# Graph layer with gathered and scattered edge rows: index tables built in group 0, first loads reordered, and the rings of gathered rows doubled

## The chip, the cores and the metric

The kernel runs on one core of one Trainium2 chip. The metric is the device time of one execution in microseconds (us). The engines are named as the profile names them: PE is TensorE (PEld its weight loads), DVE is VectorE, ACT is ScalarE, POOL is GpSimd and SP is SyncE, which here only issues transfers. A DMA is a transfer by the 16 DMA engines.

## The reference, cut to what matters

```python
# x (100000, 128), src and dst (25000,), dst sorted; edge_attr (25000, 64); all float32
h = jnp.maximum(_layernorm(x, axis=-1), 0.0)
m_in = jnp.concatenate([h[src], edge_attr], axis=1)
messages = jax.nn.relu(m_in @ msg_w1 + msg_b1) @ msg_w2 + msg_b2
aggregated = jax.ops.segment_sum(messages, dst, num_segments=100000)
u_in = jnp.concatenate([h, aggregated], axis=1)
out = x + jax.nn.relu(u_in @ upd_w1 + upd_b1) @ upd_w2 + upd_b2
```

Each node row is normalised, goes through a two-layer update and is added to itself. A node at which edges end also gets the sum of their messages ahead of the update. There are four times as many nodes as edges, so most nodes have no edge.

## The kernel before, in words

The work is cut into 49 groups. Group g holds 2048 nodes (16 tiles of 128 rows, in the buffer `xin`, one 1 MB load) and 512 edges (4 tiles). First every node is updated as if it had no edge, and its row is stored to `out_dram`. For the edges the kernel gathers the rows of their sources into `xs` and of their ends into `xd`, forms messages, sums them along the sorted edges with a scan (`run`, line 875), updates the end rows with that sum, and scatters these rows over the rows in `out_dram`.

All orders are written out by hand: each engine has one program, and semaphores hold it where it needs another's result. What matters here:

- POOL issues the gathers (line 499: 4 DMAs for `xs`, 4 for `xd` of a group) and the scatters (line 504: 4 DMAs of a group). At step g it gathers group g + 2, then scatters group g - 1. A gather into a buffer waits until that buffer's last use is over; there are 4 buffers of each kind. The first scatter waits for tables of row numbers, `out_idx` and `row_idx`, which are made in group 1 (`end_rows` and `scatter_tables`, DVE lines 818 to 842, and eight small PE instructions of lines 935 and 1026).
- The rows of groups 0 and 1 are gathered with a small table, `first_idx` (line 403), that is made from the first 1024 entries of `src` and `dst` (`raw`, lines 276 to 278). All later ones use `in_idx`.
- DVE, in group g, takes the statistics of group g + 1 (line 687: 16 node tiles, 4 of `xs`, 4 of `xd`), which need those gathers landed, forms the variance (up to `st_v`, line 718), runs the scan of group g (line 875), and then goes on with `st_r`, the reciprocal of the root (line 724), up to `shift` (line 748), normalises node tiles and adds results to `xin`.
- ACT takes the square root between `st_v` and `st_r` (`root`, line 588). It normalises the other tiles and evacuates PSUM: `evac_u(g, k)` (line 616) writes `uT` for quarter k of the nodes, and waits for PE's product of that quarter, `update(g, k)` (line 949). PE's program runs, per group, from the output product of quarter 3 (line 962) over the next group's first products to the message product that the scan reads (lines 1014 to 1018) and on to `update(g, 2)`.
- SP issues the loads and stores of everything else. The first node tile is loaded by ACT (line 577); those of groups 1 and 2 by SP, before the row that marks equal neighbours (`mrow`, line 786) is stored and loaded back as `mask`.

Of the kernel before, what the change touches and what calls it, by code (L numbers as in the profile page):

```python
# [6 lines left out]
def bass_preln_gnn(  # L7
# [50 lines left out]
    AHEAD = 2  # L58
    assert 2 * DE == P and C == 4 and T == 16 and 8 < TV < 12
    assert G == -(-EDGES // GE) and LAST % R == 0  # L60
# [19 lines left out]
    with ctx:  # L80
# [41 lines left out]
        xs = [sb(f"xs{s}", [P, C, D]) for s in range(R)]  # L122
        xd = [sb(f"xd{s}", [P, C, D]) for s in range(R)]
# [53 lines left out]
        s_src = [sem(f"s_src{s}") for s in range(R)]  # L177
        s_store = [sem(f"s_store{s}") for s in range(R)]
        s_keep = [sem(f"s_keep{s}") for s in range(R)]
        s_scat = [sem(f"s_scat{s}") for s in range(R)]  # L180
# [51 lines left out]
        def filled(i, k, slots):  # L232

            return (R // slots) * i + k // slots + 1

        def landed(g):

            return 2 * C * 16 * (g // R + 1) - (C * 16 if g % R == 0 else 0)
# [21 lines left out]
        def _(sp):  # L260
# [19 lines left out]
            load_keys(dst)  # L280
            load_src(src)
# [61 lines left out]
            def step(i, k):  # L343
                g = R * i + k
                static = isinstance(g, int)
                if not static or g > 0:
                    keep_rows(g - 1, (k - 1) % R)
                if not static or g + 3 <= LAST:
                    if not static or g > 0:
                        sp.wait_ge(s_store[(k - 1) % R], 16 * filled(i, k - 1, R))  # L350
                    load_x(NODE_LAST if static and g + 3 == LAST else (g + 3) * GN, (k + 3) % R)
# [8 lines left out]
            def last_step():  # L360
# [3 lines left out]
                keep_rows(LAST - 1, last_before)  # L364
# [5 lines left out]

            for k in range(R):
                step(0, k)
            with sp.Fori(1, LAST // R - 1) as i:
                for k in range(R):
                    step(i, k)
            for k in range(R):
                step(LAST // R - 1, k)
            last_step()
            for k in range(R):
                sp.wait_ge(s_keep[k], 16 * (LAST // R))  # L380
# [4 lines left out]
        def _(pool):  # L385
# [111 lines left out]
            def gather(n, t, g):  # L497
                for c in range(C):
                    pool.indirect_dma_start(t[:, c, :], None, x,  # L499
                                            bass.IndirectOffsetOnAxis(in_idx[:, g, n, c:c + 1], 0)).then_inc(s_src[g % R], 16)  # L500

            def scatter(g, table):
                for c in range(C):
                    pool.indirect_dma_start(out, bass.IndirectOffsetOnAxis(table[:, g, c:c + 1], 0), xd[g % R][:, c, :], None,  # L504
                                            bounds_check=NODES - 1, oob_is_err=False).then_inc(s_scat[g % R], 16)

            pool.wait_ge(s_in_idx, 2)

            for g in range(G):
                n, old = g + AHEAD, g + AHEAD - R  # L510
                if n < G:
                    if old >= 0:
                        pool.wait_ge(s_ye, 2 * old + 1)
                    gather(0, xs[n % R], n)
                    if old >= 0:
                        pool.wait_ge(s_scat[n % R], 16 * C * (old // R + 1))
                        pool.wait_ge(s_keep[n % R], 16 * (old // R + 1))
                    gather(1, xd[n % R], n)
# [8 lines left out]
            for k in range(R):  # L527
                pool.wait_ge(s_scat[k], 16 * C * (LAST // R))

            with pool.If(late != 0):  # L530
                pool.wait_ge(s_store[LAST % R], 16 * (LAST // R + Q))
                for k in range(R):
                    pool.wait_ge(s_keep[k], 16 * (LAST // R))
# [14 lines left out]
            pool.wait_ge(s_scat[LAST % R], 16 * C * (LAST // R + 1))  # L548
# [3 lines left out]
        def _(act):  # L552
# [15 lines left out]
            def norm_edges(s, r, js):  # L568

                for j in js:  # L570
                    t, tile, k = (xs[r], ys, j) if j < C else (xd[r], yd, j - C)
# [512 lines left out]
```

## Time and profile before

| | |
|---|---|
| median of 3 runs | 802.09 us (801.16 to 802.75) |
| profiled execution, its own time | 805.23 us |
| its span from first to last instruction | 803.4 us |
| mean granted TensorE clock | 0.988 of full speed |
| busy: PE, DVE, ACT, POOL | 745.4, 733.7, 665.3, 574.6 us |

The span leaves out 1.83 us that lie before the first and after the last instruction. A busy engine is one with an instruction in work; issuing and waiting do not count, and the spans on POOL are rough, so that POOL's 574.6 us say little about how much time is left on it.

### The profile page before, as it was taken

What the parts mean: (1) busy time and instruction counts of PE and PEld (TensorE: products, weight loads), DVE (VectorE), ACT (ScalarE), POOL (GpSimd) and SP (SyncE); (2) the same over time, 40 slices, a digit from 0 to 9 for tenths busy, and PEclk for the clock granted to TensorE, in tenths of its full rate; (3) what the DMA queues carried; (4) which work ended last, traced back from release to release, by engine and by line L of the source; (5) the groups of instructions that cost most, each with busy time, mean ns of one, the idle gap of its engine ahead of it and who ended that gap; (6) DMA issues with size and microseconds to landing.
All of it is one profiled execution on the core that took longest, in us unless ns stands there. A gap on an engine that the chain in (4) does not pass through costs nothing.

```text
span 803.4 us, 15333 instructions
## 1 busy us (share of the span) xinstructions
PE 745.4 (93%) x4193; PEld 548.1 (68%) x4242; DVE 733.7 (91%) x2687; ACT 665.3 (83%) x1480; POOL 574.6 (72%) x599
## 2 busy tenths in 40 slices
PE   1789999999999999999999999999999989999982
PEld 1467777777767767777766766777777667777662
DVE  4899999999989989999999999999999989999861
ACT  2678989989888978998988888898889879898871
POOL 5726777777777777777777777777777777777732
PEclk9999999999999999999999999999999999999997
DMA  7344666665666656666567666657657665766421
GB/s 233 122 164 163 228 207 213 240 228 193 235 236 196 220 205 232 193 246 235 190 235 242 196 218 225 228 193 251 226 191 247 234 195 212 247 217 204 173 98 57
DMA packets 75262, 166.01 MB, mean 207 GB/s; under 512 B 39404, under 2 KB 46852, under 8 KB 62764
## 3 DMA queue, kind: packets, MB, share of 16 engines
q1 hardware_dynamic: 54780, 127.48, 44.8%
q0 software_dynamic: 18816, 36.12, 15.3%
q10 hardware_dynamic: 1584, 1.44, 0.7%
q8 instruction: 35, 0.57, 0.3%
q14 instruction: 47, 0.39, 0.1%
HBM read 90.59 MB, written 76.86 MB: 208 GB/s over the span
## 4 chain that ended last, share of the span: by engine, by line
POOL 56%; issue 30%; PE 6%; DVE 3%; DMA 3%; POOLq 0%; ACT 0%; SPq 0%; DVEq 0%
POOL out_dram L504 21%; POOL xs L499 18%; POOL xd L499 16%; PE bO L962 2%; PE bP L949 1%; PE bT L940 1%; POOL xs L403 1%; DMA xd<-in_x_dram,first_idx 1%; DMA xd<-in_x_dram,in_idx 1%; POOL xd L403 1%; DMA run<-in_dst_dram 1%; DVE xin L850 0%; DVE y L757 0%; POOLq L504 0%; DVE st L687 0%
## 5 line engine op out<-in xcount | busy, mean ns | idle before, releaser
L504 POOL DMA_INDIRECT out_dram<-xd,row_idx x192 | 191.1, 995 | 86.2 <-issue 74.0
L499 POOL DMA_INDIRECT xs<-in_x_dram,in_idx x188 | 183.1, 974 | 57.3 <-issue 56.4
L499 POOL DMA_INDIRECT xd<-in_x_dram,in_idx x188 | 179.9, 957 | 58.9 <-issue 56.1
L962 PEld LDWEIGHTS bO<-U,uT 128*128 128x128 f32 x1568 | 196.1, 193 | 27.9 <-issue 27.4
L962 PE MATMUL bO<-U,uT 128*128 128x128 f32 x1568 | 210.7, 278 | 0.9
L949 PE MATMUL bP<-hT,U1a 128*128 128x512 f32 x392 | 206.4, 608 | 0.9
L559 ACT ACTIVATE y<-xin,shift,rstd 128x128 f32<-128x128 f32 x344 | 158.9, 491 | 0.0
L687 DVE BATCH_NORM_STATS2 st<-xin 128x6 f32<-128x128 f32 x784 | 155.8, 274 | 0.0
L616 ACT ACTIVATE uT<-bP,c 128x512 f32<-128x512 f32 x196 | 133.4, 681 | 23.3 <-PE bP L949 23.3
L940 PE MATMUL bT<-ident,y 128*128 128x128 f32 x784 | 121.3, 278 | 27.5 <-ACT y L559 16.5
L850 DVE TENSOR_TENSOR xin<-bO,xin 128x512 f32<-128x512 f32 x196 | 133.0, 679 | 9.3 <-PE bO L962 9.3
L757 DVE TENSOR_SCALAR y<-xin,mean,rstd 128x128 f32<-128x128 f32 x440 | 129.2, 356 | 5.9 <-DVE rstd L737 0.9
L940 PEld LDWEIGHTS bT<-ident,y 128*128 128x128 f32 x784 | 90.9, 142 | 60.3 <-ACT y L559 37.8
L554 ACT ACTIVATE hT<-bT 128x512 f32<-128x512 f32 x196 | 115.2, 588 | 7.8 <-PE bT L940 7.8
L572 ACT ACTIVATE ys<-xs,shift,rstd 128x128 f32<-128x128 f32 x196 | 80.8, 482 | 31.4 <-DVE shift L748 31.4
L949 PEld LDWEIGHTS bP<-hT,U1a 128*128 128x128 f32 x392 | 67.6, 193 | 53.7 <-issue 53.1
L754 DVE COPY bO<-c 128x512 f32<-128x512 f32 x146 | 101.1, 692 | 1.7
L572 ACT ACTIVATE yd<-xd,shift,rstd 128x128 f32<-128x128 f32 x196 | 85.5, 490 | 0.0
L687 DVE BATCH_NORM_STATS2 st<-xs 128x6 f32<-128x128 f32 x196 | 42.1, 276 | 25.1 <-DMA xd<-in_x_dram,in_idx 18.9
L875 DVE TENSOR_TENSOR_SCAN run<-mask,run,bM 128x512 f32<-128x512 bf16 x49 | 62.2, 1269 | 0.5 <-PE bM L1018 0.5
L962 PEld LDWEIGHTS bE<-U,ueT 128*128 128x128 f32 x392 | 51.5, 191 | 1.8
L1016 PE MATMUL bM<-zT,V 128*128 128x512 f32 x98 | 50.0, 592 | 2.6
(109 smaller groups left out, 886.0 us busy)
## 6 DMA issues: line engine op xcount, KB each, us to landing
xin<-in_x_dram SPq DMA_DIRECT2D x48, 1024.0 KB
out_dram<-xin SPq DMA_DIRECT2D x48, 1024.0 KB, 4.2
erow_dram<-xd SPq DMA_DIRECT2D x48, 256.0 KB
ea<-in_edge_attr_dram SPq DMA_DIRECT2D x49, 128.0 KB, 3.1
mask<-mask_dram SPq DMA_DIRECT2D x49, 128.0 KB, 3.3
out_dram<-xd,row_idx POOLq DMA_INDIRECT x192
xs<-in_x_dram,in_idx POOLq DMA_INDIRECT x188
xd<-in_x_dram,in_idx POOLq DMA_INDIRECT x188
```

What stands on the lines that cost most here:

```text
L499: pool.indirect_dma_start(t[:, c, :], None, x, bass.IndirectOffsetOnAxis(in_idx[:, g, n, c:c + 1], 0)).then_inc(s_src[g % R], 16)
L504: pool.indirect_dma_start(out, bass.IndirectOffsetOnAxis(table[:, g, c:c + 1], 0), xd[g % R][:, c, :], None, bounds_check=NODES - 1, oob_i ...
L554: return nc.scalar.activation(o, i, ACT.Relu, scale=SQD)
L559: last = nc.scalar.activation(y[s][:, j, :], xin[r][:, j, :], ACT.Identity, scale=rstd[s][:, j:j + 1], bias=shift[s][:, j:j + 1])
L572: last = nc.scalar.activation(tile[s][:, k, :], t[:, k, :], ACT.Identity, scale=rstd[s][:, T + j:T + j + 1], bias=shift[s][:, T + j:T + j ...
L616: nc.scalar.activation(uT[k][:, :, :].rearrange("d c p -> d (c p)"), bP[0][:, :], ACT.Relu, bias=c1[:, 0:1]).then_inc(a_u, 1)
L687: last = nc.vector.bn_stats(st[:, j, :], t[:, k, :])
L757: return V_.tensor_scalar(y[s][:, k, :], xin[r][:, k, :], mean[s][:, k:k + 1], rstd[s][:, k:k + 1], ALU.subtract, ALU.mult)
L850: V_.tensor_tensor(out=o, in0=bO[q % 2][:, :], in1=o, op=ALU.add).then_inc(v_out, 1)
L940: last = nc.tensor.transpose(bank[:, k * P:(k + 1) * P], t, ident[:, :])
L949: mm(bP[0][:, :], U1a[:, :], h[:, :], start=True, stop=True).then_inc(p_pre, 1)
L962: last = mm(bank[:, c * D:(c + 1) * D], u[:, c, :], U2[:, :], start=False, stop=c == 3, skip_group_check=seeded)
```

## The change

It has five parts. (1) The gathered rows get 8 buffers each, and POOL gathers group g + 4 at step g. (2) The tables for the scatter are made in group 0: the DVE part `end_rows` moves ahead of group 0 and loses a reduction, PE's part moves to group 0, and the two copies move from DVE to ACT. (3) ACT's square root for group g + 2 moves behind the last node tile and `evac_u(g, 2)`. (4) The load of the first node tile moves from ACT's queue to SP's, behind the sorted keys; those of groups 1 and 2 wait until the first gathered rows have landed. (5) `mrow` is made by ACT from the opposite comparison (1 minus it).

```diff
+    RE, EDGE_AHEAD = 8, 4
-        xs = [sb(f"xs{s}", [P, C, D]) for s in range(R)]
-        xd = [sb(f"xd{s}", [P, C, D]) for s in range(R)]
+        xs = [sb(f"xs{s}", [P, C, D]) for s in range(RE)]
+        xd = [sb(f"xd{s}", [P, C, D]) for s in range(RE)]
...
             load_keys(dst)
+            load_x(0, 0)
             load_src(src)
...
             load_attr(0, 0)
-            load_x(GN, 1)
             load_attr(GE, 1)
-            load_x(2 * GN, 2)
-
             sp.wait_ge(s_mrow, 1)
             sp.dma_start(mask_dram, mrow[:, :]).then_inc(s_mstore, 16)
+            sp.wait_ge(s_xs0, C * 16)
+            load_x(GN, 1)
             sp.wait_ge(s_mstore, 16)
             load_mask(0, 0)
             load_mask(1, 1)
+            sp.wait_ge(s_src[0], landed(0))
+            load_x(2 * GN, 2)
...
+            for n in range(AHEAD, EDGE_AHEAD):
+                gather(0, xs[n], n)
+                gather(1, xd[n], n)
             for g in range(G):
-                n, old = g + AHEAD, g + AHEAD - R
+                n, old = g + EDGE_AHEAD, g + EDGE_AHEAD - RE
...
+            act.wait_ge(s_firsts, 1)
+            nc.scalar.activation(mrow[:, :], first, ACT.Copy, scale=-1.0, bias=1.0).then_inc(s_mrow, 1)
             root(0, slice(0, T + C))
...
-                if more:
-                    root(g + 2)
                 norm_tiles(s, k % R, range(T - 1, T))
                 evac_u(g, 2)
+                if more:
+                    root(g + 2)
+                if g == 0:
+                    act.wait_ge(s_idx_ps, 1)
+                    act.wait_ge(s_skip, 1)
+                    act.wait_ge(s_late_flag, 1)
+                    nc.scalar.activation(out_idx[:, :, :].rearrange("p g c -> p c g"),
+                                         bE[:, 0:C * G].rearrange("p (c g) -> p c g", c=C), ACT.Copy).then_inc(s_idx, 1)
+                    nc.scalar.activation(row_idx[:, :, :].rearrange("p g c -> p c g"),
+                                         bE[:, 0:C * G].rearrange("p (c g) -> p c g", c=C), ACT.Identity,
+                                         bias=skip[:, 0:1]).then_inc(s_idx, 1)
...
-            V_.tensor_tensor(out=mrow[:, :], in0=d_cur, in1=d_prev, op=ALU.is_equal).then_inc(s_mrow, 1)
...
-                V_.tensor_scalar(bad, df, bound[:, 0:1], None, ALU.is_ge).then_inc(s_idc, 1)
-                dve.wait_ge(s_idc, 6)
-                V_.reduce_sum(bad_sum[:, 1:2], bad, axis=AX.X).then_inc(s_bad, 1)
+            V_.tensor_scalar(bad_sum[:, 1:2], d_cur[:, GE - 1:GE], bound[:, 0:1], None, ALU.is_ge).then_inc(s_bad, 1)
...
-                if g == 0:
-                    end_rows()
-                if g == 1:
-                    scatter_tables()
...
-                if g == 1:
-                    pe.wait_ge(v_oute, 1)
+                if g == 0:
+                    pe.wait_ge(s_starts, 1)
                     pe.wait_ge(s_idf, 1)
                     index_columns(wf, bE).then_inc(s_idx_ps, 1)
```

On ACT, in every group but the first and the last, around the root. Here `y` is the last node tile, `uT` is `evac_u(g, 2)`, and `hT` the scaled relu that `update(g, 3)` on PE reads. Before:

```order
56 L559 ACTIVATE y<-xin,shift,rstd 128x128
57 L647 ACTIVATE bO<-c 128x512
58 L588 ACTIVATE st_root<-st_v 128x24
59 L559 ACTIVATE y<-xin,shift,rstd 128x128
60 L616 ACTIVATE uT<-bP,c 128x512
61 L554 ACTIVATE hT<-bT 128x512
```

And now:

```order
57 L566 ACTIVATE y<-xin,shift,rstd 128x128
58 L656 ACTIVATE bO<-c 128x512
59 L566 ACTIVATE y<-xin,shift,rstd 128x128
60 L625 ACTIVATE uT<-bP,c 128x512
61 L595 ACTIVATE st_root<-st_v 128x24
62 L561 ACTIVATE hT<-bT 128x512
```

The root has moved from ahead of the last tile to behind `uT`, and so behind the wait for `update(g, 2)`.

On POOL, from the first gather with `in_idx` (row 14 and following are the 16 gathers with `first_idx`, alike in both). Before:

```order
650 L499 DMA xs<-in_x_dram,in_idx 128x128 x4
651 L499 DMA xd<-in_x_dram,in_idx 128x128 x4
652 L499 DMA xs<-in_x_dram,in_idx 128x128 x4
653 L499 DMA xd<-in_x_dram,in_idx 128x128 x4
654 L522 TENSOR_LOAD flags
655 L504 DMA out_dram<-xd,row_idx 100000x128 x4
656 L499 DMA xs<-in_x_dram,in_idx 128x128 x4
```

And now:

```order
650 L503 DMA xs<-in_x_dram,in_idx 128x128 x4
651 L503 DMA xd<-in_x_dram,in_idx 128x128 x4
652 L503 DMA xs<-in_x_dram,in_idx 128x128 x4
653 L503 DMA xd<-in_x_dram,in_idx 128x128 x4
654 L503 DMA xs<-in_x_dram,in_idx 128x128 x4
655 L503 DMA xd<-in_x_dram,in_idx 128x128 x4
656 L503 DMA xs<-in_x_dram,in_idx 128x128 x4
657 L503 DMA xd<-in_x_dram,in_idx 128x128 x4
658 L529 TENSOR_LOAD flags
659 L508 DMA out_dram<-xd,row_idx 100000x128 x4
660 L503 DMA xs<-in_x_dram,in_idx 128x128 x4
```

Four groups of gathers now stand ahead of the first scatter where two stood; after that each scatter is followed by one group of gathers as before.

On DVE, the end of the part ahead of group 0 as it is now; `c_hi` to `bias_parts` and the statistics of line 706 were there before, one behind the other:

```order
45 L832 COPY bias_parts<-c_mid 1x256
46 L834 CAST bias_parts<-c_rest 1x256
47 L836 TENSOR_TENSOR flat<-flat 49x512
48 L837 TENSOR_SCALAR bound<-gidx 49x1
49 L838 TENSOR_SCALAR lastg<-gidx 49x1
50 L840 TENSOR_SCALAR bound<-bound,lastg 49x1
51 L842 SCALAR_TENSOR_TENSOR flat<-flat 49x512
52 L845 TENSOR_SCALAR bad_sum<-flat,bound 49x1
53 L706 BN_STATS st<-xin 128x6 x16
```

Six instructions have come in between; before they stood, with a 49x512 comparison and a reduction more, in the middle of group 0.

## Rows read from the trace of the kernel before

**Rows 1.** The page's chain that ended last: share of the span by engine.

```profile
POOL 56%; issue 30%; PE 6%; DVE 3%; DMA 3%; POOLq 0%; ACT 0%; SPq 0%; DVEq 0%
```

**Rows 2.** Timeline of POOL, scatters of groups 0 and 1: start, duration, instruction [idle before].

```profile
63.83 1.02 POOL L504 DMA_INDIRECT out_dram<-xd,row_idx  x1 [16.18 <-issue]
...
79.11 1.02 POOL L504 DMA_INDIRECT out_dram<-xd,row_idx  x1 [0.30 <-issue]
```

**Rows 3.** Line 841: its duration in ns, and who waited for it (us, times).

```profile
L841 DVE TENSOR_SCALAR row_idx<-bE,skip x1: 565/565/565, 62.0 to 62.0; 128x196 int32<-128x196 f32 x1
...
  POOL out_dram L504: 16.2, 1
```

**Rows 4.** Waits of all engines: waiter, releaser, us in total, times, longest.

```profile
DVE st L687 <- DMA xd<-in_x_dram,in_idx: 18.9, 14, 3.4
```

**Rows 5.** Timeline of DVE in group 5, from its scan to the next.

```profile
118.15 1.27 DVE L875 TENSOR_TENSOR_SCAN run<-mask,run,bM 128x512 f32<-128x512 bf16 x1
119.34 0.27 DVE L724 RECIPROCAL st_r<-st_root 128x24 f32<-128x24 f32 x1
...
120.96 0.28 DVE L748 SCALAR_TENSOR_TENSOR shift<-mean,rstd 128x24 f32<-128x24 f32 x1
...
133.07 1.27 DVE L875 TENSOR_TENSOR_SCAN run<-mask,run,bM 128x512 f32<-128x512 bf16 x1
```

**Rows 6.** Timeline of ACT in the same stretch.

```profile
118.92 0.69 ACT L616 ACTIVATE uT<-bP,c 128x512 f32<-128x512 f32 x1 [0.64 <-PE bP L949]
119.50 0.59 ACT L554 ACTIVATE hT<-bT 128x512 f32<-128x512 f32 x1
...
121.29 1.65 ACT L572 ACTIVATE ys<-xs,shift,rstd 128x128 f32<-128x128 f32 x4 [0.58 <-DVE shift L748]
122.84 0.67 ACT L616 ACTIVATE uT<-bP,c 128x512 f32<-128x512 f32 x1
...
133.91 0.69 ACT L616 ACTIVATE uT<-bP,c 128x512 f32<-128x512 f32 x1 [0.72 <-PE bP L949]
```

**Rows 7.** Groups by line: instruction, count, busy us, mean ns of one, idle before.

```profile
L748 DVE SCALAR_TENSOR_TENSOR shift<-mean,rstd 128x24 f32<-128x24 f32 (+2 forms) x50 | 9.3, 186 | 0.1
```

**Rows 8.** Timeline of all engines ahead of group 0.

```profile
5.69 0.21 DVE L678 CAST run<-run 16x128 f32<-16x128 int32 x1 [3.73 <-DMA run<-in_dst_dram]
...
11.49 0.94 POOL L403 DMA_INDIRECT xs<-in_x_dram,first_idx  x1 [0.30 <-issue]
...
17.93 0.88 DVE L687 BATCH_NORM_STATS2 st<-xs 128x6 f32<-128x128 f32 x4 [5.37 <-DMA xs<-in_x_dram,first_idx]
...
19.64 0.22 ACT L588 ACTIVATE st_root<-st_v 128x20 f32<-128x20 f32 x1 [4.94 <-DVE st_v L718]
19.89 0.28 DVE L724 RECIPROCAL st_r<-st_root 128x20 f32<-128x20 f32 x1 [0.28 <-ACT st_root L588]
...
23.11 0.68 DVE L786 TENSOR_TENSOR mrow<-flat 49x512 bf16<-49x512 int32 x1
...
34.23 0.87 DVE L687 BATCH_NORM_STATS2 st<-xs 128x6 f32<-128x128 f32 x4 [0.76 <-DMA xd<-in_x_dram,first_idx]
```

**Rows 9.** DMA issues: count, median us from issue to landing.

```profile
xs<-in_x_dram,first_idx POOLq DMA_INDIRECT x8, 4.6
```

**Rows 10.** Timeline of DVE in group 0: first of `end_rows`, and the instruction after it.

```profile
42.30 0.67 DVE L820 TENSOR_TENSOR flat<-flat 49x512 f32<-49x512 int32 x1
...
44.98 1.48 DVE L757 TENSOR_SCALAR y<-xin,mean,rstd 128x128 f32<-128x128 f32 x5
```

**Rows 11.** Timeline of DVE: the scans of groups 2 and 48.

```profile
73.10 1.27 DVE L875 TENSOR_TENSOR_SCAN run<-mask,run,bM 128x512 f32<-128x512 bf16 x1
...
782.00 1.28 DVE L875 TENSOR_TENSOR_SCAN run<-mask,run,bM 128x512 f32<-128x512 bf16 x1 [0.51 <-PE bM L1018]
```

**Rows 12.** Stretches: length, each engine's busy us (instructions), PEclk, DMA share, GB/s.

```profile
46.10:49.51 3.41, 3.38 (x10) 2.23 (x11) 3.41 (x10) 0.87 (x2) 1.25 (x2) 0.50 0.32 119
...
766.31:769.73 3.42, 3.33 (x13) 2.95 (x14) 3.21 (x12) 2.34 (x6) 0.66 (x1) 0.50 0.07 28
```

More of the change, by code:

```diff
@@ L176, in bass_preln_gnn @@
         s_mask = [sem(f"s_mask{s}") for s in range(2)]
-        s_src = [sem(f"s_src{s}") for s in range(R)]
+        s_src = [sem(f"s_src{s}") for s in range(RE)]
         s_store = [sem(f"s_store{s}") for s in range(R)]
-        s_keep = [sem(f"s_keep{s}") for s in range(R)]
-        s_scat = [sem(f"s_scat{s}") for s in range(R)]
+        s_keep = [sem(f"s_keep{s}") for s in range(RE)]
+        s_scat = [sem(f"s_scat{s}") for s in range(RE)]
         s_late, s_back = sem("s_late"), sem("s_back")
@@ L369, in last_step @@
                                  xin[k][:, 4 * q:4 * q + 4, :]).then_inc(s_store[k], 16)
-            for k in range(R):
[L372 to L380, printed above, removed]
+            for k in range(RE):
+                step(0, k)
+            with sp.Fori(1, LAST // RE - 1) as i:
+                for k in range(RE):
+                    step(i, k)
+            for k in range(RE):
+                step(LAST // RE - 1, k)
+            last_step()
+            for k in range(RE):
+                sp.wait_ge(s_keep[k], 16 * (LAST // RE))
+            for k in range(R):
                 sp.wait_ge(s_store[k], 16 * (LAST // R + Q * (k == 0)))
@@ L526, in _ @@
                     scatter(g - 1, row_idx)
-            for k in range(R):
-                pool.wait_ge(s_scat[k], 16 * C * (LAST // R))
+            for k in range(RE):
+                pool.wait_ge(s_scat[k], 16 * C * (LAST // RE))
             with pool.If(late != 0):
                 pool.wait_ge(s_store[LAST % R], 16 * (LAST // R + Q))
-                for k in range(R):
-                    pool.wait_ge(s_keep[k], 16 * (LAST // R))
+                for k in range(RE):
+                    pool.wait_ge(s_keep[k], 16 * (LAST // RE))
                 with pool.Fori(0, LAST) as g:
@@ L566, in norm_tiles, with norm_edges @@
                         last.then_inc(s_y3, 1)
-            def norm_edges(s, r, js):
+            def norm_edges(g, js):
+                s = g % 2
                 for j in js:
-                    t, tile, k = (xs[r], ys, j) if j < C else (xd[r], yd, j - C)
+                    t, tile, k = (xs[g % RE], ys, j) if j < C else (xd[g % RE], yd, j - C)
                     last = nc.scalar.activation(tile[s][:, k, :], t[:, k, :], ACT.Identity,
@@ L607, in _ @@
             act.wait_ge(s_ln, LN)
-            norm_edges(0, 0, range(C))
+            norm_edges(0, range(C))
             act.wait_ge(p_hT, 1)
@@ L647, in group @@
                     nc.scalar.activation(quad_of(bO[1]), c2_quad, ACT.Copy).then_inc(a_seed, 1)
+                norm_tiles(s, k % R, range(T - 1, T))
+                evac_u(g, 2)
                 if more:
                     root(g + 2)
-                norm_tiles(s, k % R, range(T - 1, T))
-                evac_u(g, 2)
+                if g == 0:
[7 more added lines that the diff above has]
+                                         bias=skip[:, 0:1]).then_inc(s_idx, 1)
                 act.wait_ge(p_hT, Q * g + 4)
@@ L833, in scatter_tables @@
-            def scatter_tables():
-                dve.wait_ge(s_idx_ps, 1)
-                V_.tensor_copy(out_idx[:, :, :].rearrange("p g c -> p c g"),
-                               bE[:, 0:C * G].rearrange("p (c g) -> p c g", c=C)).then_inc(s_idx, 1)
+            V_.tensor_tensor(out=same_next, in0=d_cur, in1=d_next, op=ALU.is_equal).then_inc(s_idc, 1)
+            V_.tensor_scalar(bound[:, :], gidx[:, :], float(GN), float(GN), ALU.mult, ALU.add).then_inc(s_idc, 1)
+            V_.tensor_scalar(lastg[:, :], gidx[:, :], float(LAST), float(FAR), ALU.is_equal, ALU.mult).then_inc(s_idc, 1)
@@ new lines, in _ @@
+            dve.wait_ge(s_idc, 4)
+            V_.tensor_scalar(bound[:, :], bound[:, :], float(NODE_LAST), lastg[:, 0:1], ALU.min, ALU.add).then_inc(s_idc, 1)
+            dve.wait_ge(s_ends, 2)
+            V_.scalar_tensor_tensor(out=wf, in0=same_next, scalar=float(FAR), in1=df,
+                                    op0=ALU.mult, op1=ALU.add).then_inc(s_idf, 1)
+            dve.wait_ge(s_idc, 5)
+            V_.tensor_scalar(bad_sum[:, 1:2], d_cur[:, GE - 1:GE], bound[:, 0:1], None, ALU.is_ge).then_inc(s_bad, 1)
```

74 lines of the change are left out of this document (31 added, 43 removed).

## The prediction

> **What bounds the kernel now.** The page's chain that ended last comes first: over half of it is POOL, and nearly all the rest is issue [rows 1]. POOL's timeline shows what that is. From the first scatter on, POOL never stops: scatter 0 begins at 63.83 us, scatter 1 at 79.11, and the 12 DMAs between follow each other with 0.30 us of issue [rows 2]. So a group costs POOL 15.28 us, 1.27 per DMA, though its records are only about 1 us long; the 0.30 is part of the cost and not idle time.
>
> Before that first scatter POOL stood still for 16.18 us, and the views of line 841 say for what: for `row_idx`, made in group 1 [rows 2, 3]. POOL never gets that time back, because DVE is faster: its scans of groups 5 and 6 lie 14.92 us apart, with no wait between them [rows 5]. So DVE catches up with POOL again and again, and its list of waits shows the result, 18.9 us in 14 waits for gathered rows [rows 4]. Over the whole kernel the groups take (782.00 - 73.10) / 46 = 15.41 us from scan 2 to scan 48 [rows 11], which is POOL's pace plus the jitter of those waits. The reader is to see two paces close together: POOL's 15.3 and the compute engines' 14.9.
>
> **The parts of the change that free POOL.** The tables now come in group 0, ahead of anything that POOL needs them for: by POOL's order four groups of gathers (two of them new in that place) stand before the first scatter, so the 16.18 us go. That is not the whole lead: each group's gathers now go ahead of two more groups of scatters (4 DMAs, about 5.2 us each), and POOL starts about 2.3 us sooner (below). Together each gather comes about 16.2 + 10.4 + 2.3 = 28.9 us earlier than now, and needs no wait for a ring of 8. DVE waits for gathers at most 3.4 us today [rows 4], so unless the compute engines gain more than about 29 us over the kernel, they don't meet POOL again. If nothing else changed, the groups would then run at 14.92.
>
> **The root's move takes most of it back.** In an undisturbed group, ACT runs its root in idle time: after it and the last tile it still waits 0.64 to 0.72 us for PE's `update(g, 2)` before `uT` [rows 6]. DVE needs the root right after the scan. Now the root stands behind that wait, and a loop closes through four engines. Its length, from rows of group 5:
> - DVE, `st_r` start to `shift` end: 119.34 to 120.96, and 0.19 for the mean `shift` (0.28 in this group): 1.81 [rows 5, 7].
> - to ACT's `ys` at 121.29: 0.05; from there to the end of `evac_u(g, 3)`, 122.84 + 0.67 = 123.51: 2.22 [rows 6].
> - from there PE works without a gap to speak of through the next group's products up to `update(g+1, 2)`; ACT's `uT` starts at 133.91: 10.40 [rows 6].
> - now new: ACT's next instruction starts 0.58 after such a `uT` (118.92 to 119.50) [rows 6], and the root takes 0.25 from its start to DVE's start (19.64 to 19.89) [rows 8].
>
> The sum is 1.81 + 0.05 + 2.22 + 10.40 + 0.58 + 0.25 = 15.31 us, or 15.40 with this group's own `shift`. DVE alone needs 14.92, so it now waits about 0.4 us in each group ahead of `st_r`. PE's other entry, `hT` behind the root, comes later by the root's length at most, 0.22 [rows 8]. That branch joins the loop at PE's output of quarter 3, which waits for `evac_u(g, 3)` and so for the 1.81 of DVE that the other branch takes meanwhile; so I cost it at nothing. Without that cover it would add up to 0.22 per group. I take 15.3 us for a group: the lower end is 14.92 (the wait is hidden after all), the upper 15.6 (15.40 with `hT`'s delay). That is about POOL's pace; the rings and the tables therefore gain far less per group than the waits of today suggest. Against the 15.41 of today it is 46 x 0.11 = 5 us from scan 2 to scan 48.
>
> **The start.** DVE's first long wait is 5.37 us for the first four gathers, to 17.93 [rows 8]. Two loads of 1 MB now wait for these gathers and no longer run beside them. The node tile's load also leaves its place ahead of the index load, for which DVE waits 3.73 us today [rows 8]; that wait can shrink by 0 to 3.7, and I take 2.3. The fourth gather is then issued at 11.49 - 2.3 = 9.2. With today's median landing, 4.6 after issue [rows 9], which has the loads beside it, it lands at 13.8 at the latest. DVE without the wait would be there at 17.93 - 5.37 = 12.56, a little later because its own node tile now loads later, behind the keys. I take 12.9 (12.6 to 13.9), so 5.0 us are gained. ACT gives 0.2 of them back: `mrow` now stands on ACT between `first` and the first root, with a table load behind it, so the first root starts slightly after `st_v` is ready. DVE without `mrow` gains 0.6 (its 0.68 less overlap) [rows 8], and the next gathers, for `xd`, may land 0.4 late because the load for group 1 now falls on them. `end_rows` comes forward: 44.98 - 42.30 = 2.68 us today [rows 10], without its comparison and reduction about 1.75. Gains so far 5.0 - 0.2 + 0.6 - 0.4 = 5.0, less 1.75, plus the 0.76 that DVE waits at 34.23 [rows 8], less 0.4 for what the two late loads may do there: the statistics of 34.23 start at about 30.6, 3.6 us sooner.
>
> From there to scan 2 it is 73.10 - 34.23 = 38.9 us today [rows 8, 11]. `end_rows` leaves (-2.68), so do the tables on DVE (two conversions like the 0.565 us one, -1.0) [rows 3], and about 2.1 us of waits in groups 0 and 1, for PE above all, which are what two groups of 14.92 and these parts leave over and which the late tables bring. New are two small DVE instructions in group 0 (+0.3), the two copies that ACT now makes ahead of `hT`, which hold PE and through it DVE (+0.8), and the loop's extra 0.4 in group 1. That makes 38.9 - 5.8 + 1.5 = 34.6. So scan 2 is at 30.6 + 34.6 = 65.2, 7.9 us sooner; the range of the start is 5 to 10.
>
> **The sum.** Scan 48 at 65.2 + 46 x 15.3 = 769.0 instead of 782.00, 13.0 us sooner. What follows, group 48, the last stores and scatter 48, is not changed, and POOL has run out of gathers by then. The profiled execution has 805.23 us, so the changed one 792.2; the median of the runs shown is 3.14 below the profiled one, which gives 789.1 us.
>
> **The rivals.**
> - *The root costs nothing and POOL is free* (12%). It would need PE to run ahead of DVE by 0.4 us in each group. For it: PE has some small gaps. Against it: `uT` waits for PE in the undisturbed group [rows 6], and PE's stretch is full. It gives 14.92 for a group: scan 48 at 64.8 + 46 x 14.92 = 751, 31 us sooner, about 771.
> - *The pace stays* (9%): the loop is 15.4 to 15.5, or POOL's 15.28 plus waits still rules in the late groups, so that only the start is gained: 793 to 800.
> - *TensorE's clock falls* (7%, ends on the other side). Three times ahead of the last scatters the granted clock was 0.50, 1.2 GHz instead of 2.4, for 3.41 us [rows 12]. One of the three lies in group 0, so the 14 waits for gathers [rows 4] brought it at most twice. A stretch at half the clock costs up to 1.7 us on the loop. The gain of 13 us is gone after eight such stretches; one in each of 46 groups would cost 78 us and give 867. A wait of 0.4 us per group speaks against it. [...]
> - The rest (72%) is the forecast, 784 to 796 by itself: 15.2 to 15.4 for a group, and the start's range.
>
> **How the numbers follow.** The likeliest is 789. A range of 776 to 799 holds the forecast and most of the case that the pace stays, and leaves out the fast rival and the fall of the clock. 0.2% (1.6 us) is about what a measurement of this kernel can tell from no change. Faster than 800.5: the forecast, the fast rival and most of the third, 0.90; the same 0.04; slower, the clock or a loop over 15.58, from where the gain of the start is spent, 0.06.
>
> **What would show it.** Right: POOL has no wait of 16 us ahead of the first scatter, DVE's waits for `xs` and `xd` after group 1 are near nothing, and in their place stands a wait of DVE for ACT's `st_root` ahead of `st_r`, some 0.4 us in nearly each of 47 groups, with ACT waiting for PE ahead of `uT` about as long as it idles today for `st_v` and `uT` together; scans 15.3 apart; the first statistics of `xs` near 12.9. Wrong: scans 14.9 apart with no such wait (the fast rival); waits for gathered rows still on DVE's list (POOL rules); stretches of 0.50 in the granted clock in most groups. It would also be wrong if the first gathers still land near 17, because what held them was not the two loads.

## The result, and the profile after

| | before | changed |
|---|---|---|
| median, range, runs | 802.26 us (801.16 to 804.23, 7) | 799.39 us (798.27 to 799.71, 7) |
| ratio of the times, 95% interval | | 0.9958 (0.9946 to 0.997) |
| profiled execution: own time, span | 805.23, 803.4 us | 799.39, 797.6 us |
| scans of groups 0, 1, 2 and 48 begin at | 37.63, 56.28, 73.10, 782.00 us | 34.02, 52.58, 68.32, 773.28 us |
| from the scan of group 48 to the end of the span | 21.4 us | 24.3 us |

The change makes the kernel 0.4% faster. The forecast was 789.1 us with a range of 776 to 799; the median lies 10 us above the one and 0.4 us above the other.

The page's chain that ended last has turned round. Where POOL and issue held most of it [rows 1], it is now PE's and ACT's work:

```profile
PE 85%; ACT 7%; DVE 2%; issue 2%; DMA 1%; POOL 0%; ACTq 0%; POOLq 0%; DVEq 0%
```

The list of waits (waiter, releaser, us in total, times, longest) says the same. No wait of DVE for gathered rows is left in it [rows 4], and the 16 us of POOL for `row_idx` are gone [rows 3]. In their place DVE waits for the root in each group:

```profile
ACT uT L625 <- PE bP L956: 52.2, 50, 1.7
...
POOL out_dram L508 <- DMA out_dram<-xin: 33.8, 6, 12.6
DVE st_r L743 <- ACT st_root L595: 18.7, 49, 1.8
...
PE bP L956 <- ACT hT L561: 3.9, 1, 3.9
```

POOL now even stands still for stored rows, 33.8 us in six waits, so it has time to spare. The loop that the prediction summed can be walked in the timeline of DVE in group 5, from its scan to the next:

```profile
114.28 1.27 DVE L884 TENSOR_TENSOR_SCAN run<-mask,run,bM 128x512 f32<-128x512 bf16 x1
115.89 0.30 DVE L743 RECIPROCAL st_r<-st_root 128x24 f32<-128x24 f32 x1 [0.34 <-ACT st_root L595]
...
117.54 0.17 DVE L767 SCALAR_TENSOR_TENSOR shift<-mean,rstd 128x24 f32<-128x24 f32 x1
129.60 1.27 DVE L884 TENSOR_TENSOR_SCAN run<-mask,run,bM 128x512 f32<-128x512 bf16 x1
```

and of ACT in the same stretch:

```profile
115.05 0.69 ACT L625 ACTIVATE uT<-bP,c 128x512 f32<-128x512 f32 x1 [1.03 <-PE bP L956]
115.64 0.21 ACT L595 ACTIVATE st_root<-st_v 128x24 f32<-128x24 f32 x1
115.75 0.59 ACT L561 ACTIVATE hT<-bT 128x512 f32<-128x512 f32 x1
...
117.75 1.65 ACT L580 ACTIVATE ys<-xs,shift,rstd 128x128 f32<-128x128 f32 x4 [0.80 <-DVE shift L767]
119.30 0.67 ACT L625 ACTIVATE uT<-bP,c 128x512 f32<-128x512 f32 x1
...
130.37 0.69 ACT L625 ACTIVATE uT<-bP,c 128x512 f32<-128x512 f32 x1 [1.04 <-PE bP L956]
```

From `st_r` to the end of `shift` 1.82 us, to `ys` 0.04, to the end of `evac_u(g, 3)` 2.22, to the next `uT` behind PE 10.40, and from there to DVE's next `st_r` 0.84 (115.05 to 115.89): 15.32 us. Groups 2 to 47 take (773.28 - 68.32) / 46 = 15.325 us each. Before, `uT` waited for PE 35 times [rows 6], while DVE waited for the root only twice in the whole kernel; now the root stands behind that wait. In the kernel before:

```profile
ACT uT L616 <- PE bP L949: 23.3, 35, 1.0
...
DVE st_r L724 <- ACT st_root L588: 1.1, 2, 0.8
```

### The profile page after: what moved, and what is told of

Same layout as the page of the kernel before. It is cut to its first block, busy times and chain, and to the rows that moved or that the text cites. A ratio compares the mean times of both kernels' runs of the same rounds, so it can differ in the third digit from the quotient of the medians.

```text
span 797.6 us, 15252 instructions
## 1 busy us (share of the span) xinstructions
PE 751.0 (94%) x4242; PEld 550.5 (69%) x4242; DVE 732.8 (92%) x2683; ACT 662.6 (83%) x1483; POOL 572.6 (72%) x599
## 4 chain that ended last, share of the span: by engine, by line
PE 85%; ACT 7%; DVE 2%; issue 2%; DMA 1%; POOL 0%; ACTq 0%; POOLq 0%; DVEq 0%
PE bP L956 22%; PE bO L969 19%; PE bT L947 14%; PE bE L969 5%; PE bP L1006 5%; PE bM L1025 5%; PE bP L1009 5%; PE bM L1023 5%; ACT uT L625 3%; ACT hT L561 2%; PE bM L947 1%; PE bM L1021 1%; PE bE L963 1%; DMA b<-in_L_gnn_msg_b_dram 1%; DVE st L706 1%
## 5 line engine op out<-in xcount | busy, mean ns | idle before, releaser
L503 POOL DMA_INDIRECT xd<-in_x_dram,in_idx x188 | 177.6, 945 | 57.3 <-issue 57.3
L969 PE MATMUL bE<-U,ueT 128*128 128x128 f32 x392 | 52.2, 276 | 0.0
L1006 PE MATMUL bP<-eaT,W1b 128*128 128x256 f32 x196 | 50.4, 380 | 0.0
```

The costliest lines, as they stand in the source:

```text
L503: pool.indirect_dma_start(t[:, c, :], None, x, bass.IndirectOffsetOnAxis(in_idx[:, g, n, c:c + 1], 0)).then_inc(s_src[g % RE], 16)
L969: last = mm(bank[:, c * D:(c + 1) * D], u[:, c, :], U2[:, :], start=False, stop=c == 3, skip_group_check=seeded)
```

## Experiments

In what was expected of them, "the version with the early root" and the like are kernels of this section; "the time" is a median where rounds were run, and one execution otherwise. Ratios are to the kernel before in the same session, with 95% intervals.

### What the root's place costs

The first kernel is the changed one with the root back ahead of the last tile.

```diff
+                if more:
+                    root(g + 2)
                 norm_tiles(s, k % R, range(T - 1, T))
                 evac_u(g, 2)
-                if more:
-                    root(g + 2)
```

> The changed kernel with ACT's root back ahead of the last node tile, all else as changed. Loop theory: the root behind evac_u(g, 2) is what makes a group 15.32 us; without it DVE's undisturbed 14.92 to 14.95 us returns, the wait of DVE for st_root (18.7 us in 49) goes, scan 48 comes at about 755 instead of 773.3, and the time is about 781 us (778 to 785). Rival, POOL theory: 15.28 us for 12 DMAs on POOL is the bound in any case, so scans stay 15.3 apart, DVE waits for gathered rows again and the time stays at 797 to 801 us.

Measured: 778.28 us (777.38 to 780.04, 5 runs), ratio 0.9694 (0.9678 to 0.9709). Its scans of groups 5 and 6 and its list of waits:

```profile
109.90 1.27 DVE L884 TENSOR_TENSOR_SCAN run<-mask,run,bM 128x512 f32<-128x512 bf16 x1
...
124.79 1.27 DVE L884 TENSOR_TENSOR_SCAN run<-mask,run,bM 128x512 f32<-128x512 bf16 x1
```

```profile
ACT st_root L595 <- DVE st_v L737: 13.2, 42, 4.4
...
DVE st_r L743 <- ACT st_root L595: 3.3, 2, 1.8
```

Groups take 14.89 us here, (751.09 - 65.15) / 46 = 14.91 in the mean, and the root waits for DVE, not DVE for the root. The scan of group 48 comes at 751.09 us, earlier than the 755 that were expected, since group 0 did not lose what it lost in the changed kernel (a later section). So one part of the change, the one that moved a 0.2 us instruction by two places on ACT, costs 21 us, and the others together gain 25 (the ratio of 0.9694 on some 803). The second kernel asks which of the two places it is. Against the first kernel the root goes one place further back; the second kernel also has the copies of group 0 where a later section puts them.

```diff
+                norm_tiles(s, k % R, range(T - 1, T))
                 if more:
                     root(g + 2)
-                norm_tiles(s, k % R, range(T - 1, T))
                 evac_u(g, 2)
```

> The version with the early root and the copies behind ueT (777.7 us), with the root one place later: behind the last node tile, but ahead of evac_u(g, 2). Loop theory: what costs is the wait for PE's update(g, 2); a root ahead of it still falls into ACT's idle time of 0.6 us there, groups stay at 14.9 us, and the time is 777 to 778.5 us. Rival: it is the later place on ACT as such, half a microsecond behind st_v for the tile, and groups take 15.1 us or more, 786 us and up.

Measured: 776.98 us (776.61 to 778.37, 4 runs), ratio 0.9669 (0.9645 to 0.9693). Groups take (752.10 - 66.07) / 46 = 14.91 us, and DVE's wait for the root, which the changed kernel had in every group, is down to two:

```profile
DVE st_r L743 <- ACT st_root L595: 3.7, 2, 2.2
```

Behind the tile but ahead of `evac_u(g, 2)` the root costs nothing: the wait for PE's `update(g, 2)` is the link that closes the loop. The third kernel makes the same move alone, in the kernel before.

> The kernel before with only ACT's root moved behind evac_u(g, 2). Loop theory: the loop of 15.3 us for a group now lies beside POOL's 15.28 us, so groups take 15.35 to 15.5 us, DVE waits for st_root in most groups and hardly for gathered rows, and the time is the same or up to 4 us more: 801 to 806. Rival: the loop needs another part of the change, the root costs nothing here, DVE's waits stay at the gathered rows and the time is within 0.2% of before.

Measured: 802.15 us (800.55 to 803.7, 12 runs) against 803.36 (17 runs), ratio 0.9983 (0.9971 to 0.9995). The loop is there without the rest of the change:

```profile
DVE st_r L724 <- ACT st_root L588: 14.9, 49, 0.8
```

DVE's waits for rows gathered with `in_idx` [rows 4] have left the list, and groups take (779.66 - 74.10) / 46 = 15.34 us instead of 15.41. So the root's move alone loses nothing, since POOL's 15.28 us lay beside it. That a group even gets 0.07 us shorter neither theory had said (the loop theory had 15.35 to 15.5); we read it as jitter that leaves the meeting of the two paces, but no run separates that. The time fits both theories; the waits decide for the loop.

### What the rings are worth

Rings of 4 and gathers two groups ahead, first in the changed kernel, then with the early root as well.

```diff
-    RE, EDGE_AHEAD = 8, 4
+    RE, EDGE_AHEAD = 4, 2
```

> The changed kernel with 4 buffers of each gathered kind and gathers two groups ahead, as before the change; the early tables, the loads and the late root stay. Loop theory: with 15.32 us for a group POOL's 15.28 us is never late, so the doubled rings are worth nothing here: 799 us, within 1.6 us of the changed kernel, and no wait of DVE for gathered rows. Rival: the short rings bring waits of DVE for gathered rows back, 15.4 us for a group, some 4 us more: 803. On the tail: if POOL's last instruction (8.9 us after its work is over, 6.0 before the change) depends on the depth of the rings, it is 6 us here and the kernel gains up to 2.9 us by that alone.

Measured: 796.2 us (796.05 to 797.93, 5 runs), ratio 0.9913 (0.9899 to 0.9927): some 3 us faster than with rings of 8. Groups take 15.36 us, no wait of DVE for gathered rows is listed, and from the scan of group 48 to the end it is 21.4 us again. Beside a loop of 15.3 us the longer rings free DVE from no wait, and they cost 2.9 us at the end.

> The changed kernel with the root back in its old place and 4 buffers of each gathered kind, gathers two groups ahead; only the early tables and the reordered loads are left of the change. POOL's lead theory: the tables of group 0 alone let POOL start its scatters some 16 us sooner, DVE needs about 0.35 us per group less than POOL's 15.28 us, 16 us over 46 groups, so the lead lasts nearly to the end: 14.95 to 15.05 us for a group, 780 to 786 us. Rival: POOL's pace binds without the rings, waits of DVE for gathered rows appear by the middle, 15.2 to 15.4 us for a group, 793 to 801 us.

Measured: 786.78 us (785.6 to 790.56, 5 runs), ratio 0.9807 (0.9785 to 0.9829), 0.8 us past the lead theory's range. Groups take 15.16 us in the mean from scan 2 to scan 48, not 14.95 to 15.05. In its list of waits the gathers are back:

```profile
DVE st L706 <- DMA xd<-in_x_dram,in_idx: 9.6, 9, 2.6
```

The first of these nine waits ends at 436 us, so the lead lasts over half of the kernel and not nearly to its end; there the rival was right, though not in its price of 793 us and more. Scan 48 comes at 762.69 us, 11.6 later than with rings of 8, of which the tail gives 2.9 back. So the rings are worth 8.5 us at 14.9 us for a group. The third kernel asks whether by their lead or by fewer waits for buffers: 8 buffers, gathers two ahead, early root.

> The changed kernel with the root in its old place, 8 buffers, but gathers only two groups ahead. If POOL's last instruction depends on buffers or semaphores it is 8.89 us; if on how far ahead the gathers go, 5.95. On the rings: what rings of 8 gave with the early root (778.3 against 786.8 us with rings of 4) is the lead of two groups more or the freedom from waits for buffers. Lead theory: the lead of POOL is spent as with rings of 4, 11 us of waits for gathered rows in the second half, about 787 to 789 us. Rival: the waits for buffers of rings of 4 were what cost; then 778.

Measured: 788.22 us, and DVE waits 10.0 us in 10 waits for gathered rows. It is the lead: in this one execution more buffers without more lead gain nothing.

### The 3 us of group 0

The two copies of the tables on ACT moved from ahead of `hT` to behind `ueT`, in the changed kernel and then with the early root.

```diff
-                if g == 0:
-                    act.wait_ge(s_idx_ps, 1)
...
                 relu_scaled(hT[1][:, :], bT[1][:, :]).then_inc(a_hT, 1)
                 act.wait_ge(v_run, g + 1)
                 nc.scalar.activation(ueT[:, :, :].rearrange("d c p -> d (c p)"), run[s][:, :], ACT.Relu,
                                      bias=c1[:, 0:1]).then_inc(a_ue, 1)
+                if g == 0:
+                    act.wait_ge(s_idx_ps, 1)
...
```

> The changed kernel, late root and all, with ACT's two table copies of group 0 moved from ahead of hT to behind ueT. Theory: the 3 us that group 0 lost (18.55 us from scan 0 to scan 1, against 15.66 with the root in its old place) come from PE's wait of 3.90 us for hT, which the copies cause, and from the half clock of 6.83 us that follows it. With the copies away PE waits about 2 us, the clock stays at 1.00, scan 0 to 1 takes 15.5 to 16 us, and the time is 796.5 us (796 to 797). Rival: the late root alone is what delays hT and brings the half clock; then scan 0 to 1 still takes over 18 us and the time is 799.

Measured: 797.35 us (796.16 to 797.78, 6 runs), ratio 0.9929 (0.9912 to 0.9945). The stretch in question in the changed kernel (length, then busy us of PE, PEld, DVE, ACT and POOL with their instructions, PEclk, DMA share, GB/s):

```profile
34.00:36.00 2.00, 0.00 (x0) 0.00 (x0) 1.93 (x7) 0.50 (x2) 1.70 (x2) 1.00 0.22 66
...
38.00:40.00 2.00, 2.00 (x8) 1.48 (x7) 1.97 (x7) 1.90 (x5) 1.45 (x2) 0.50 0.42 104
40.00:42.00 2.00, 2.00 (x11) 1.84 (x9) 0.86 (x2) 0.89 (x3) 1.64 (x2) 0.50 0.26 68
```

and in this one:

```profile
34.00:36.00 2.00, 1.24 (x5) 0.80 (x6) 1.97 (x5) 0.92 (x3) 1.39 (x3) 1.00 0.13 43
...
38.00:40.00 2.00, 1.93 (x14) 1.73 (x15) 1.97 (x6) 2.00 (x6) 1.39 (x3) 1.00 0.54 143
40.00:42.00 2.00, 2.00 (x16) 1.76 (x16) 2.00 (x6) 2.00 (x7) 1.70 (x2) 1.00 0.26 74
```

PE's wait for `hT` falls from 3.90 to 0.93 us, the clock stays full, and scan 0 to scan 1 takes 14.99 instead of 18.55 us. From scan 0 to scan 2 it is 30.69 us instead of 34.30, and scan 2 comes at 65.07 us. Not all of that is left at the end: both the medians and the two profiled executions differ by 2.0 us, and the time is 0.35 us over the range expected. Of what is lost on the way, 1.1 us lie between scans 2 and 48, where groups take 15.35 us in the mean, a good part of them 15.4; what lengthens these, the run doesn't show.

> The changed kernel with the root back in its old place and the two copies of group 0 behind ueT. The clock did not fall in group 0 there, so only PE's wait for hT of 3.7 us is to be had: if it is on the path, scan 0 to 1 goes from 15.66 to about 14.9 and the time from 778.3 to 777.5 us; rival: DVE sets that stretch and nothing is gained, 778.3. A stretch of half clock elsewhere in the first groups would make it 780 to 781.

Measured: 777.7 us (776.86 to 778.24, 5 runs), ratio 0.9689 (0.9672 to 0.9706). Scan 0 to scan 1 took 14.95 us against 15.66 in the profiles, as expected; the 0.6 us of the medians are within their spread. (The 3.7 us of the expectation are two standstills of PE in root_old, 2.41 us for the last tile and 1.22 for `hT`; the clock stayed full behind them.) So it takes the copies and the late root together to bring the 3.90 us and the half clock.

### The start

With early root and late copies, first the loads of node tiles 1 and 2 back ahead of the mask, waiting for nothing:

```diff
             load_attr(0, 0)
+            load_x(GN, 1)
             load_attr(GE, 1)
+            load_x(2 * GN, 2)
...
-            sp.wait_ge(s_xs0, C * 16)
-            load_x(GN, 1)
...
-            sp.wait_ge(s_src[0], landed(0))
-            load_x(2 * GN, 2)
```

> The version with the root in its old place and the copies behind ueT (777.7 us), with the loads of the node tiles of groups 1 and 2 back ahead of the mask, waiting for nothing, as before the change; the first tile stays on SP. Theory: beside two loads of 1 MB the first gathers land 6.4 us after their issue instead of 3.9, DVE's first statistics of gathered rows start at about 15 us instead of 12.5, and the kernel is 2 to 2.5 us slower: 780. Rival: what brought them forward is only that the first node tile is now loaded behind the keys; then the statistics stay at 12.5 to 13 and the time at 778.

Measured: 778.13 us (777.33 to 780.22, 4 runs), ratio 0.9688 (0.9656 to 0.9721), and the first statistics of gathered rows at 12.78 us. The theory falls.

```profile
12.78 0.86 DVE L704 BATCH_NORM_STATS2 st<-xs 128x6 f32<-128x128 f32 x4
```

Then the first node tile back on ACT's queue, with the other two loads late:

> The same version with the load of the first node tile back on ACT's queue, as before the change; the loads for groups 1 and 2 still wait for gathered rows. Theory: this load alone held the first index load and the first gathers: the conversion of the raw keys comes at 5.7 us instead of 2.7, the first statistics of gathered rows at 15.5 to 18 instead of 12.7, and the time is 2.5 to 5 us more, 780 to 783. Rival: either reordering alone is enough; then the statistics come at 13 to 14 and the time at 778 to 779.

Measured: 778.86 us (777.68 to 781.23, 4 runs), ratio 0.9704 (0.9675 to 0.9733). The raw keys are converted at 5.95 us, the first gather starts at 7.71 and the statistics at 14.56:

```profile
14.56 0.87 DVE L706 BATCH_NORM_STATS2 st<-xs 128x6 f32<-128x128 f32 x4 [1.59 <-DMA xs<-in_x_dram,first_idx]
```

With neither half of the reordering, in the kernel before, it was 17.93 us [rows 8], with the tile alone 12.78, with the late loads alone 14.56, with both 12.72. So the late loads gain 3.4 us where the tile is ahead of the keys, and next to nothing where it is behind them. This fits a picture in which the first gathers must not run beside the loads: in loads_back the four are issued some 2.7 us sooner than before, the last at 8.83 us, and the loads, issued at 10.68 and 11.93, come mostly too late to meet them. When the single gathers landed, no run shows. With one half in place the other is worth little more than 1 us by the medians.

### The tail: POOL's last instruction

What follows the last scatter is one instruction of POOL, a DRAIN, that the timeline leaves out because it belongs to the sequencer; the view of the kernel's closing line has it (min/median/max in ns, start in us). In the changed kernel:

```profile
L81 POOLq DRAIN  x1: 8889/8889/8889, 788.5 to 788.5; - x1
```

POOL's program goes past its wait for the last scattered rows at 788.3 us, so this is all the kernel still waits for. In the kernel before it was:

```profile
L80 POOLq DRAIN  x1: 5949/5949/5949, 797.2 to 797.2; - x1
```

The two kernels with rings of 4 above have 5949 ns too, and the early root leaves 8889 as it is. Six kernels, all with the early root, and all but scat4 with the late copies too, look for what it goes with (root_old and ring8_ahead2, with the early root alone, are in the table as well): the scatters' semaphores, semaphores as such, the place of buffers, the lead, and the semaphores that the gathers raise.

> The changed kernel with the root in its old place, 8 buffers of each kind, and the semaphores on which the scatters are counted cut from 8 to 4. Three theories of POOL's last instruction, 8.89 us with rings of 8 and 5.95 with rings of 4 whatever else differs: it grows with the number of semaphores used (12 more with rings of 8, 0.245 us each): 7.91 us here; with those that POOL's own DMAs raise (8 more, 0.37 each): 7.42; with the buffers or with how far ahead the gathers go: 8.89 still. The time then is 777.3, 776.8 or 778.3 us.

> The same version with rings of 4, gathers two ahead, and 12 semaphores that nothing uses, so that as many are held as with rings of 8. If POOL's last instruction grows with the semaphores that a program holds, it is 8.9 us; if with anything else, 5.95. The time is 785 to 788 us otherwise.

> The same version with rings of 4, gathers two ahead, and 8 more buffers of the same size that nothing uses, so that all that lies behind them in memory lies where rings of 8 put it. If POOL's last instruction depends on where things lie it is 8.9 us; if on the buffers in use, 5.95.

> The same version with rings of 8 and gathers six groups ahead. POOL's last instruction took 5.95 us with rings of 4 and two ahead, 8.24 with 8 and two, 8.89 with 8 and four. If it grows with how far ahead the gathers go, it is 9.5 us here; if with the freedom left in the ring (rings less twice the lead), it falls to 6 to 8 us. The rest of the time is as with four ahead, since DVE waits for no gathered rows there: 777 to 779 us.

> The version with the early root and late copies, rings of 8, gathers two ahead, and the semaphores that count the gathers cut from 8 to 4. POOL's last instruction was 8.24 us with 8 of them. If it goes by the semaphores of the gathers, it is 5.95 us; if by the buffers, 8.24. The time is 785 to 788 us.

> The same version with rings of 4, gathers two ahead, and 8 semaphores that count the gathers. POOL's last instruction was 5.95 us with 4 of them. If it goes by the semaphores of the gathers, it is 8.24 us; if by the buffers, 5.95. The time is 785 to 789 us.

| kernel | buffers | lead | semaphores of gathers, scatters | DRAIN, us | time, us |
|---|---|---|---|---|---|
| root_old | 8 | 4 | 8, 8 | 8.89 | 778.28 |
| scat4 | 8 | 4 | 8, 4 | 8.89 | 777.84 (4 runs) |
| ring8_ahead6 | 8 | 6 | 8, 8 | 8.56 | 777.81 (1) |
| ring8_ahead2 | 8 | 2 | 8, 8 | 8.24 | 788.22 (1) |
| ring8_ahead2_src4 | 8 | 2 | 4, 8 | 5.95 | 785.54 (1) |
| ring4_src8 | 4 | 2 | 8, 4 | 8.24 | 787.46 (1) |
| ring4_sems (12 unused) | 4 | 2 | 4, 4 | 5.95 | 788.77 (1) |
| ring4_bufs (8 unused) | 4 | 2 | 4, 4 | 5.95 | 788.31 (1) |

The pair that decides, with 8 buffers and 4 such semaphores, and with 4 buffers and 8:

```profile
L82 POOLq DRAIN  x1: 5949/5949/5949, 777.4 to 777.4; - x1
```

```profile
L82 POOLq DRAIN  x1: 8236/8236/8236, 777.0 to 777.0; - x1
```

It follows the number of semaphores on which the gathers are counted: 2.29 us for four more, with 4 buffers or 8. Semaphores that are only held, the scatters' semaphores and the buffers change nothing. The lead adds 0.65 us at four groups and 0.33 at six, which fits neither of the two theories of ring8_ahead6. All these lengths lie whole steps of 0.327 us apart: seven for the four semaphores, two for a lead of four groups and one for six. So something seems to be counted; what it is, and what POOL does in that time, these runs don't show.

### A version that beats both

Early root, late copies, rings of 8 with the lead of four, and 4 semaphores for the gathers. Two groups four apart would then count on one semaphore, so POOL first waits until the statistics of group n - 4 are done:

```diff
+    RS = 4
...
-        s_src = [sem(f"s_src{s}") for s in range(RE)]
+        s_src = [sem(f"s_src{s}") for s in range(RS)]
...
+                    pool.wait_ge(s_tiles_stats, 2 * (n - RS + 1))
                     gather(0, xs[n % RE], n)
```

> The version with the early root and late copies, rings of 8, gathers four ahead, with 4 semaphores for the gathers instead of 8, and a wait of POOL that keeps two groups from counting on one semaphore at once (the statistics of group n - 4 are done before group n is gathered). If POOL's last instruction goes by these semaphores alone, it is 5.95 us; if the lead adds the 0.65 us that it added with 8, it is 6.6. POOL does not stop for the new wait, since DVE is ahead of it there; groups stay at 14.9 us. So 774.3 to 775.5 us, against 777.7 with 8. Rival: the new wait costs POOL its lead, waits for gathered rows come back, and the time is 779 or more.

> The same kernel with its 8 semaphores, measured before as late_copies_root_old: 777.7 us again, with POOL's last instruction at 8.89 us, some 2.3 to 2.9 us above the one with 4.

Measured: 775.11 us (774.15 to 775.39, 5 runs), ratio 0.9653 (0.9628 to 0.9679), against 777.3 us (776.44 to 777.64, 5 runs), ratio 0.9683 (0.9657 to 0.9708), of the same kernel with 8. The ranges don't touch, the DRAIN is 6.6 us as expected, and POOL's lead is kept: groups take 14.92 us in both, and DVE waits for no rows gathered with `in_idx`.

```profile
L82 POOLq DRAIN  x1: 6602/6602/6602, 766.5 to 766.5; - x1
```

The Trainium skill, DMA: Bandwidth & Descriptors, Why a DMA increments its semaphore by 16 and not by 1, advises one semaphore for each slot in flight, because a shared count can be reached by a later transfer. No run here shows such an early pass, and with the added wait no two groups in flight count on one semaphore. What these two kernels show is the price of the four more semaphores, 2.29 us of DRAIN and 2.2 of the time.

## Why the prediction was wrong, point by point

- **POOL as the bound, and the tables that free it: right.** POOL's stall of 16 us and DVE's waits for gathered rows are gone, and with the early root nothing meets POOL again over 46 groups of 14.91 us.
- **"The root's move takes most of it back": right, and the main term.** 15.31 us were summed from rows of before, 15.32 measured, term for term within 0.02. The wait is 0.33 or 0.34 us in nearly every group (0.4 forecast). Taking 15.3 for 15.325 cost 1.2 us over 46 groups. The root's delay of `hT` costs nothing that the sum would need. Of the rivals, "the root costs nothing" is refuted by the trace, though its scan 48 at 751 is where the early root does put it (751.09); that the time is 778 and not its 771 is for the most part the tail and the step from profile to median, below.
- **The fall of TensorE's clock: wrong as a rival, right to be feared in one place.** With some 47 waits of DVE of a third of a microsecond, and 0.2 us of idle time of PE per group, the granted clock is 1.00 from 43 to 783 us:

```profile
43.00:783.00 740.00, 726.58 (x4136) 533.42 (x4134) 701.33 (x2549) 638.43 (x1430) 539.13 (x555) 1.00 0.64 214
```

  So the 867 us of a fall in every group are far off. The Trainium skill, TensorE: Matmul & The Clock Gate, HAM oscillation, describes a loop in which PE's wait for a transfer is longer than the work between two such waits, and which starts each round at the low clock. The waits of this loop are far shorter than the work between them, and no run here shows a loop like that one.
- **"The pace stays" at 793 to 800: right by chance.** The time lies in that rival's range, but neither of its causes is there: groups take 15.325 us, not 15.4 to 15.5, and POOL rules nowhere.

- **The start: the numbers right, the working not.** Statistics at 12.51 us (12.9) and 30.57 (30.6). But "two loads no longer run beside the gathers" isn't what gained the 5 us on its own: the tile's place alone does as much (loads_back). And "ACT gives 0.2 of them back" was 1.4: `mrow` (0.63) and the table load behind it (1.28) end at 15.63 us, over 1 us after `st_v`, and DVE waits 1.75 us for the root; `st_r` comes 3.38 us after the first statistics where it was 1.96. Smaller gains in other terms hid this.
- **"The two copies that ACT now makes ahead of `hT` (+0.8)": the first step that failed.** Scan 2 came at 68.32 us instead of 65.2. The copies don't just take ACT's time; they wait 1.71 us for DVE's flags first, which stand behind the scan. PE stood still 3.90 us for `hT`, until 36.96, and the granted clock was at its lower level, 1.2 GHz instead of 2.4, for 6.83 us, from 36.04 to 42.87. With the copies behind `ueT` PE waits 0.93 us, the clock stays full, and scan 2 comes at 65.07 us (late_copies). From scan 0 to scan 2 the copies cost 34.30 - 30.69 = 3.6 us where +0.8 was put, which is 2.8 of the 3.1 us by which scan 2 was late. The working had priced the instructions and not the wait in front of them, nor the clock behind it.

```profile
35.50 0.52 ACT L665 ACTIVATE out_idx<-bE 128x196 int32<-128x196 f32 x1 [1.71 <-DVE flags L851]
...
36.17 0.64 ACT L561 ACTIVATE hT<-bT 128x512 f32<-128x512 f32 x1
...
36.96 2.04 PE L956 MATMUL bP<-hT,U1a 128*128 128x512 f32 x2 [3.90 <-ACT hT L561]
```

```profile
36.04:42.87 6.83, 5.91 (x21) 4.74 (x22) 4.72 (x15) 5.62 (x14) 5.04 (x6) 0.50 0.35 90
```

- **"What follows is not changed": the second step that failed.** The instructions are the same; one of them, POOL's DRAIN, takes 2.94 us more, 2.29 for the gathers' semaphores and 0.65 with the lead.
- **"The median is 3.14 below the profiled one": the third.** The profiled execution of before lay near the top of its spread (801.12 to 805.39 in 17 later runs); that of the changed kernel is its median. A difference between one execution and a median is no property of the kernel to be carried over.

The sum: 3.1 (group 0) + 1.2 (pace) + 2.9 (tail) = 7.2 us between 792.2 and 799.39, and the 3.1 that was taken off, together the 10 us. The order of the costs was right. The range's upper end lacked a tail and a group 0 that both go wrong.

## What to carry to other kernels

Before an instruction is moved behind another one, look at what that other one waits for: half a microsecond of somebody's idle time can be the link that closes a loop through four engines, and here such a loop could be summed from the rows of the old profile to 0.02 us. Price a lead in groups, not in buffers, and count what each buffer brings with it (a semaphore here). A part that frees one engine shows nothing as long as another part of the same change has slowed the next one to the same pace, so time the parts apart.

## What the runs showed of the hardware that was not expected

POOL's closing DRAIN takes 5.95 us where its gathers raise 4 semaphores and 8.24 where they raise 8, with gathers two groups ahead and although POOL has seen all its data land. It is the same to the nanosecond in kernels that differ in the root's place, the copies, the loads and the buffers: 5949 ns in seven kernels with 4 semaphores and a lead of two, 8889 ns in nine with 8 and a lead of four. And the granted clock of group 0 varies. In the two profiles where PE stood still for 3.90 and 4.40 us there (the changed kernel and ring4), it was at half (1.2 of 2.4 GHz) for 6.83 us. In fifteen other kernels of the experiments the longest standstill there was 2.06 to 2.88 us: six kept the full clock (x0_act with 2.88 us and late_copies_root_old with 2.73 among them), eight had half of it for 3.41 us (best_src4 with 2.24 and root_middle with 2.37 among them), and one for 6.83 us (loads_back with 2.77, and 17.1 us from scan 0 to scan 1). The kernel before even kept the full clock through one of 3.18 us, up to 37.81 us. So the length of the standstill alone doesn't decide it; what does is open. It is worth up to 3 us, about the spread of these kernels' runs.
